# A graph network kernel whose sum over edges scatters one fifth of them: all five fifths sorted and gathered instead

## The edit

- The scatter goes: `SPREAD`, the merging of equal rows, the four DRAM copies, their zero fills and the fold. Layer one sums five sorted groups; GpSimd zeroes `agg` on chip.
- Ahead of the loop stands the first sort by itself. Beside it ScalarE forms the sums and squared deviations of all of `x`, which is loaded to SBUF once, and the weights are turned by TensorE between atoms of the sort, with their copies on ScalarE. The first gather waits for the sort and for ScalarE's last square root.
- The dense work on `x` is spread over layer one's loop: chunk n begins at tile 14 + 28 n, and its steps stand at fixed distances behind it. `x` is loaded a second time for it.
- The scores are computed with nodes along partitions (128 x 16 instead of 8 x 256 elements for each VectorE operation of the softmax), and turned afterwards for the product.
- The weights of layer two are loaded after the last chunk of `x` work.

```diff
-SPREAD = 1
-G1 = GROUPS - SPREAD
+G1 = GROUPS
...
+XFIRST, XPERIOD = 14, 28
+X_SCORE, X_PRODUCT, X_SHIFT, X_DIVIDE, X_TURN, X_WEIGHTED, X_STORE = 6, 7, 12, 17, 20, 26, 32
+X_NORM, X_LOAD = -8, -16
...
@@ sync
-            def edge_load(b):
-                if b >= ESLOTS:
-                    sp.wait_ge(s_m1, 2 * (b - ESLOTS) + 2)
-                sp.dma_start(edge_ring[0:rows_of(b), b % ESLOTS, :, :],
-                             a["edge_attr"][b * EBLK:b * EBLK + rows_of(b) * EB, :].rearrange("(p j) f -> p j f", j=EB)
-                             ).then_inc(s_el[b % ESLOTS], 16)
...
+            for i in range(CBODIES):
+                if i == CBODIES - 1:
+                    sp.wait_ge(s_tail, 2)
+                for n in range(CHB * i, CHB * i + CHB):
+                    x_rows(n, slot2k(x_all, n), s_xl[i])
 
             def x_norm(n):
-                if n >= CHB:
-                    sp.wait_ge(s_tp, n - CHB + 1 + CHB)
-                x_rows(n, slot2k(ring, n % CHB), s_xl[n % CHB])
+                if n:
+                    sp.wait_ge(s_tp, n)
+                x_rows(n, xh, s_xn)
+
+            x_norm(0)
...
-            sp.wait_ge(s_z, 1)
-            for r in range(COPIES):
-                for n in range(sum(FILLS[:r]), sum(FILLS[:r + 1])):
-                    sp.dma_start(agg[:, n * CH:(n + 1) * CH].rearrange("p (j f) -> p j f", j=2),
-                                 aggc_dram[0].rearrange("(c j p) f -> c p j f", p=P, j=2)[n]).then_inc(s_zf[r], 16)
...
+            column_starts(0)
+            stage0 = x_events(("load", X_LOAD), ("store", X_STORE))
+            for g in STAGES[0]:
+                for t in range(TILES):
+                    for what, n in stage0.get((g, t), ()):
+                        if what == "store":
+                            pre_store(n)
+                        elif n:
+                            x_norm(n)
+                    if PLACE_ATOM + 3 in atoms_at(0, g, t):
+                        column_starts(g + 1)
+
+            sp.wait_ge(s_ps, 16 * NW)
+            sp.dma_start(lw1, a["lw1"].rearrange("(k p) f -> p k f", p=P)).then_inc(s_w3, 16)
+            sp.dma_start(wn, a["wn"].rearrange("(k p) f -> p k f", p=P)).then_inc(s_w3, 16)
...
@@ gpsimd
-            for t in range(ETILES):
-                b, j, r = t // EB, t % EB, copy_of(t)
-                if j == 0:
-                    gp.wait_ge(s_ix, b + 1)
-                if j % 2 == 0:
-                    gp.wait_ge(s_mg, t // 2 + 1)
-                if nth_on_copy(t) == 0:
-                    gp.wait_ge(s_zf[r], 16)
-                else:
-                    gp.wait_ge(s_sa[r], 16 * nth_on_copy(t))
-                gp.indirect_dma_start(out=aggc_dram[r][:, :], out_offset=bass.IndirectOffsetOnAxis(ap=idx1[:, b, j:j + 1], axis=0),
-                                      in_=merged[:, t // 2 % MSLOTS, (t % 2) * D:(t % 2 + 1) * D], in_offset=None,
-                                      compute_op=ALU.add).then_inc(s_sa[r], 16)
-            for r in range(COPIES):
-                gp.wait_ge(s_sa[r], 16 * sum(copy_of(t) == r for t in range(ETILES)))
-            gp.sem_inc(s_z, 1)
-            gp.wait_ge(s_a1, 2 + NW)
-            gp.wait_ge(s_ps, 16 * NW)
-
-            def fold_piece(to, by, n):
-                into, off = (aggc_dram[r].rearrange("(p c) f -> p (c f)", p=P)[:, n * PIECE:(n + 1) * PIECE] for r in (to, by))
-                gp.dma_start(into, off, accum_op=ALU.add).then_inc(s_fa, 16)
+            gp.memset(epsilon[:, :], EPS).then_inc(s_tail, 1)
+            gp.memset(slot2k(x_all, NW - 1), 0.0).then_inc(s_tail, 1)
+            gp.wait_ge(s_attv, MC)
+            gp.wait_ge(s_kc, 2)
+            for i in range(CBODIES):
+                gp.memset(agg[:, i * CHB * CH:(i + 1) * CHB * CH], 0.0).then_inc(s_z, 1)
+            gp.wait_ge(s_std, 1)
...
-                    if t % 8 == 7 and g < 2 and n < PIECES:
-                        if g and n == 0:
-                            gp.wait_ge(s_fa, 16 * PIECES)
-                        fold_piece(1, 2 + g, n)
...
@@ scalar
-            for r in range(2):
-                act.dma_start(aggc_dram[r].rearrange("(p c e) f -> p c (e f)", p=P, c=5),
-                              zeros.unsqueeze(1).to_broadcast([P, 5, 10 * D])).then_inc(s_zf[r], 16)
...
+            def x_sums(n):
+                act.wait_ge(s_xl[n // CHB], 16 * CHB)
+                if n % CHB >= 2:
+                    act.wait_ge(s_sum, n - 1)
+                elif n:
+                    act.wait_ge(s_dev, n - n % CHB)
+                for j in range(2):
+                    k = 2 * n + j
+                    r = act.activation(dist[:, (k % 4) * D:(k % 4 + 1) * D], x_all[:, k * D:(k + 1) * D], ACT.Identity,
+                                       accum_out=ss[:, k:k + 1])
+                r.then_inc(s_sum, 1)
...
+            def x_squares(n):
+                act.wait_ge(s_mean, n // CHB + 1)
+                if n % CHB >= 2:
+                    act.wait_ge(s_dev, n - 1)
+                for j in range(2):
+                    k = 2 * n + j
+                    r = act.activation(dist[:, (k % 4) * D:(k % 4 + 1) * D], x_all[:, k * D:(k + 1) * D], ACT.Square,
+                                       bias=mean[:, k:k + 1], accum_out=var[:, k:k + 1])
+                r.then_inc(s_dev, 1)
...
+            def first_stage():
+                for n in range(CHB):
+                    x_sums(n)
+                x_means(0)
+                for n in range(CHB):
+                    x_squares(n)
+                columns_of_vectors()
+                for n in range(7):
+                    turned_weight(n)
+                for i in range(1, CBODIES):
+                    for n in range(CHB * i, CHB * i + CHB):
+                        x_sums(n)
+                        if i == 1 and n % CHB < 5:
+                            (keys_and_values, by_heads, queries, outputs, mixing)[n % CHB]()
+                    x_means(i)
+                    for n in range(CHB * i, CHB * i + CHB):
+                        x_squares(n)
+                act.wait_ge(s_dev, NW)
+                act.wait_ge(s_tail, 2)
+                act.activation(rstd[:, :], var[:, :], ACT.Sqrt, bias=epsilon[:, :], scale=1.0 / D).then_inc(s_std, 1)
                 act.activation(wexp[:, :], vcol[:, 2 * VECS.index("wp"):2 * VECS.index("wp") + 2], ACT.Exp).then_inc(s_we, 1)
+
+            first_stage()
...
+            def scores(n):
+                act.wait_ge(s_sc, n + 1)
+                act.activation(wh[:, :, :], pA[:, 0:2 * HEADS].rearrange("p (j h) -> p j h", j=2), ACT.Identity,
+                               scale=float(DH) ** -0.5).then_inc(s_scv, 1)
+
+            def exponentials(n):
+                act.wait_ge(s_d, n + 1)
+                act.activation(wh[:, :, :], wh[:, :, :], ACT.Exp).then_inc(s_e, 1)
...
+            stage0 = x_quads((norm_relu, X_NORM), (h_out, 0), (scores, X_SCORE), (exponentials, X_SHIFT), (weights_out, X_TURN),
+                              (pre_out, X_WEIGHTED))
...
+                    if first == 0:
+                        for part_of_x, n in stage0.get(q, ()):
+                            part_of_x(n)
...
-            act.wait_ge(s_rank, G1 + 1)
-            act.wait_ge(s_fa, 16 * 2 * PIECES)
-            for n in range(FSLOTS):
-                fold_load(n)
...
@@ vector
+                    if stage == 0:
+                        if (g, t) == (0, 2):
+                            x_factors()
+                        for part_of_x, n in stage0.get((g, t), ()):
+                            part_of_x(n)
...
-            def find_same(b):
-                dve.wait_ge(s_sr, b + 1)
-                if b >= QSLOTS:
-                    dve.wait_ge(s_m1, 2 * (b - QSLOTS) + 2)
-                for j in range(EB):
-                    r = dve.scalar_tensor_tensor(out=same[:, b % QSLOTS, j, :], in0=pt[1][:, j * P:(j + 1) * P],
-                                                 scalar=skey[:, j, b:b + 1], in1=low[:, :],
-                                                 op0=ALU.is_equal, op1=ALU.mult, accum_out=seen[:, j, b:b + 1])
-                r.then_inc(s_same, 1)
...
-            def scores(n):
-                dve.wait_ge(s_sc, n + 1)
-                if n >= 2:
-                    dve.wait_ge(s_a1, n - 1 + 2)
-                at = w9[0:HEADS, n % 2, :]
-                ts(at, pt[0][0:HEADS, 0:WIN], float(DH) ** -0.5, sbias[0:HEADS, :], ALU.mult, ALU.add).then_inc(s_scv, 1)
-                dve.wait_ge(s_scv, n + 2)
-                dve.tensor_tensor(at, at, at, ALU.subtract).then_inc(s_d, 1)
...
+            def x_factors():
+                dve.wait_ge(s_std, 1)
+                pc.do(dve.reciprocal(rstd[:, :], rstd[:, :]))
+                pc.do(dve.tensor_tensor(nmr[:, :], mean[:, :], rstd[:, :], ALU.mult))
+                dve.sem_inc(s_xln, 1)
+
+            def shift(n):
+                dve.wait_ge(s_scv, n + 1)
```

(98 more changed lines are left out.)

570 lines of the change are left out of this document (176 added, 394 removed).

## The program it belongs to

```python
h = relu(layernorm(x))                                   # layer one
agg = zeros_like(x).at[src].add(edge_attr)               # 100000 rows summed by src
q = h @ Wq.T + bq; k = u[0] @ Wk.T + bk; v = u[0] @ Wv.T + bv   # 8 heads of 32
w = softmax(sum(q * k, -1, keepdims=True) / sqrt(32), axis=-1)  # over one element
cond = (w * v).reshape(n, 256) @ Wo.T + bo
x = x + relu(concat([h, agg, cond]) @ W1.T + b1) @ W2.T + b2

h = relu(layernorm(x))                                   # layer two
ht = relu(h @ lW1 + lb1)
msg = sigmoid(exp(wp) * ht[src] + bp)
s = clip(segment_sum(msg, dst), 1e-6, 0.9999999)
c = (log(s / (1 - s)) - bp) / exp(wp)
y = concat([ht, c]) @ Wn + bn
x = x + h + relu(y / max(norm(y), 1e-12))
```

## Where the time went without the edit

| | before |
|---|---|
| time, median of 3 runs | 2620.24 us (2619.07 to 2621.49) |
| span of the profiled execution | 2625.3 us |
| busy PE / DVE / ACT / POOL | 1974.8 / 1911.2 / 1320.0 / 1754.5 us |
| mean granted TensorE clock | 0.902 of full speed |
| moved by DMA | 371.10 MB, 141 GB/s |
| chain that ended last, by engine | PE 41%, DVE 17%, DMA 12%, POOL 11%, issue 11% |

### One profiled run, no edit

How to read it: one execution, slowest core, us unless ns; L and a number is a source line. 1 busy time by engine, 2 the same in 40 slices (tenths; PEclk the granted TensorE clock), 3 DMA queues, 4 the chain that set the end, 5 groups by cost and what they waited for, 6 DMA issues and landing times.

```text
span 2625.3 us, 34327 instructions
## 1 busy us (share of the span) xinstructions
PE 1974.8 (75%) x8533; PEld 1372.0 (52%) x8533; DVE 1911.2 (73%) x4995; ACT 1320.0 (50%) x4349; POOL 1754.5 (67%) x1674
## 2 busy tenths in 40 slices
PE   1389974677867977877898676796897797898884
PEld 0256652445544644644587454564564555575553
DVE  1468882776787798788588578688688689663478
ACT  0145523444744743754436644564564474474565
POOL 1468887777777777777105777777777777777503
PEclk9689986788988998988999798999898999898998
DMA  9989978734643333333365543343333333344445
GB/s 380 280 176 194 195 136 193 179 100 112 163 118 101 107 99 101 105 101 101 106 200 209 180 119 99 111 113 109 111 112 109 110 111 112 111 137 137 118 137 162
DMA packets 182981, 371.10 MB, mean 141 GB/s; under 512 B 33292, under 2 KB 102054, under 8 KB 180213
## 3 DMA queue, kind: packets, MB, share of 16 engines
q0 software_dynamic: 93168, 219.39, 33.8%
q1 hardware_dynamic: 78423, 114.54, 13.5%
q10 hardware_dynamic: 11200, 35.00, 3.5%
HBM read 282.15 MB, written 99.74 MB: 145 GB/s over the span
## 4 chain that ended last, share of the span: by engine, by line
PE 41%; DVE 17%; DMA 12%; POOL 11%; issue 11%; ACT 4%; SPq 3%; DVEq 1%; ACTq 0%; POOLq 0%
PE bank L1514 39%; POOL store L703 10%; DVE agg L1259 7%; DMA store<-in_edge_attr,idx_all 5%; DMA store<-g_table,idx_all 4%; SPq L483 1%; DMA w1bT<-turned_scratch 1%; DVE hits L1186 1%; DVE cum L1143 1%; DVE store L1450 1%; ACT dist L834 1%; POOL agg_copy L677 1%; DMA agg<-in_x 1%; ACT oh L842 1%; ACT store L776 1%
## 5 line engine op out<-in xcount | busy, mean ns | idle before, releaser
L1514 PE MATMUL bank<-store,oh 128*128 (+2 forms) x4610 | 1253.5, 410 | 397.1 <-DMA store<-in_edge_attr,idx_all 115.9
L1514 PEld LDWEIGHTS bank<-store,oh 128*128 128x128 f32 (+1 forms) x4610 | 814.0, 192 | 732.7 <-issue 434.2
L1259 DVE TENSOR_TENSOR agg<-bank,agg 128x256 f32 x1845 | 773.4, 419 | 397.5 <-PE bank L1514 305.9
L703 POOL DMA_INDIRECT store<-g_table,idx_all x785 | 769.4, 980 | 245.9 <-issue 156.3
L842 ACT ACTIVATE oh<-dist 128x128 f32<-128x128 f32 x1845 | 494.7, 302 | 653.9 <-PE bank L1514 628.2
L703 POOL DMA_INDIRECT store<-in_edge_attr,idx_all x628 | 626.0, 997 | 194.3 <-issue 131.3
L834 ACT ACTIVATE dist<-iota,nloc_all 128x128 f32<-128x128 f32 x1845 | 583.1, 387 | 61.8 <-DVE nloc_all L1231 61.8
L677 POOL DMA_INDIRECT agg_copy<-agg x160 | 262.1, 1638 | 154.7 <-ACT agg L799 64.9
L1186 DVE TENSOR_TENSOR hits<-iota,ttab 125x628 f16<-125x628 f16 x360 | 171.7, 477 | 0.0
L1190 DVE TENSOR_TENSOR oh<-hits,v 125x628 f16<-125x628 f16 x360 | 166.4, 479 | 3.2
L1190 DVE TENSOR_TENSOR store<-hits,v 125x628 f16<-125x628 f16 x360 | 165.9, 480 | 3.3
(11 more groups left out here) (211 smaller groups left out, 1926.0 us busy)
## 6 DMA issues: line engine op xcount, KB each, us to landing
agg_copy<-store ACTq DMA_DIRECT2D x4, 6400.0 KB, 38.3
agg<-in_edge_attr SPq DMA_DIRECT2D x39, 512.0 KB, 5.0
agg_copy<-agg_copy POOLq DMA_DIRECT2D x16, 800.0 KB
store<-g_table,idx_all POOLq DMA_INDIRECT x785
store<-in_x SPq DMA_DIRECT2D x48, 256.0 KB, 4.7
store<-in_edge_attr,idx_all POOLq DMA_INDIRECT x628
pre_scratch<-store SPq DMA_DIRECT2D x25, 256.0 KB, 5.3
agg<-agg_copy SPq DMA_DIRECT2D x25, 256.0 KB, 6.8
```

The lines of the kernel that those rows point to most:

```text
L703: gp.indirect_dma_start(out=store[:, at % RING * D:(at % RING + 1) * D], out_offset=None, in_=table_dram, in_offset=bass.IndirectOffsetOnA ...
L1259: dve.tensor_tensor(to, pt[n % TB][:, 0:D], to, ALU.add).wait_op(s_mm, n + 1, "sem-ge").then_inc(s_acc, 1)
L1514: return pe.matmul(o, l, r, start=start, stop=stop, skip_group_check=skip)
```

## On the chip

Change in run time: -3.9%.

| | before | after |
|---|---|---|
| time, median | 2620.86 us (2619.07 to 2624.5, 4 runs) | 2519.22 us (2517.07 to 2520.14, 4 runs) |
| ratio, with its 95% interval | | 0.9614 (0.96 to 0.9628) |
| span of the profiled execution | 2625.3 us | 2518.4 us |
| busy PE / DVE / ACT / POOL | 1974.8 / 1911.2 / 1320.0 / 1754.5 us | 2029.3 / 1911.4 / 1408.4 / 1634.1 us |
| mean granted TensorE clock | 0.902 | 0.918 |

What follows compares the result with a forecast made beforehand. GpSimd's gather issue was taken to pace both loops. From 2625 us, 266 for the earlier first gather and 10 for the dense stretch came off and 196 for more gathers was added: 2545 profiled, 2540 timed, range 2500 to 2590.

Steps and rivals of the forecast that it cites:

- start of the first gather: Stretch ahead of layer one's loop: with one sort alone there, the first gather starts near 160 us, 266 us earlier.
- layer one's gathers: Layer one's loop: 157 more gathers, 785 at 1.31 us, take 1028 us instead of 832, 196 more.
- dense stretch: Between the layers' gather loops, 211 us: 25 additions leave VectorE, at most 21 us, taken as 10 us saved.
- rest: From layer two's first gather at 1469.0 us on: 1156 us, with no change entered in the sum.
- GpSimd's issuing paces the loops: Both gather loops: GpSimd issues one indirect gather per tile, 1.33 us each in layer one, 1.28 in layer two.
- x work spread over the loop rides nearly free: Layer one's loop: x work adds about 95 us to TensorE, 19 per group, yet the gather pace should hold.
- The loop's pace of 1.31 us: Layer one's loop: each of 785 gathers was taken at 1.31 us, 1028 us in all.
- zero fills beside the keys: Head of the kernel: keys load without zero fills beside them after the change; 15 us estimated for the keys.
- The way to end slower that was named: Ahead of and in layer one's loop: gathers start near 220 us, then 1.43 us each; 2695 us timed; slower 0.06.

## Afterwards

### Why the prediction was right, and where it was off

The time was forecast at 2540 us (2500 to 2590) and was 2519.22. The main cause of the gain is that the stretch ahead of layer one's first gather shrank from 425.9 to 142.9 us, while the 157 gathers more in layer one's loop and the x work (the dense work that needs only `x`) put there cost only 185.5 us together. The table goes by the recorded executions, 2625.3 and 2518.4 us long; the medians lie 101.6 us apart.

| term | forecast | measured |
|---|---|---|
| start of the first gather | 160 us, -266 | 142.9 us, -283.0 |
| layer one's gathers | 1028 us, +196 | 1017.7 us, +185.5 |
| dense stretch | -10 | -8.8 |
| rest | 0 | -0.6 |
| sum | -80 | -106.9 |

- **GpSimd's issuing paces the loops: right.** A gather takes 0.99 us on average and the gap after it 0.30; 785 of them fill the loop's 1017.7 us. A further GpSimd instruction per gather added 190 us. With one gather of eight left out 132 us were saved and not 236: layer one's loop then took 192.5 us per group instead of 203.5, and GpSimd waited 58 us beyond its gaps, nearly all of it for TensorE. So a second bound lies 5% below the first.
- **x work spread over the loop rides nearly free: right, and it carries the whole change.** The pace was 1.296 us a gather with it, 1.293 with the x work moved ahead of the loop and 1.287 in the kernel before with the fold left out: 3 to 8 us in all. Done ahead of the loop, one chunk after another, the same work made the kernel 2801.92 us, 7% slower than before, with TensorE granted 0.64 of its clock and 12 us for each chunk. No run kept the scatter and moved the x work alone.
- **The first gather near 160 us: right in kind, 17 us too late.** The forecast added 15 us for the keys, 35 for masks, column starts and their trip through DRAM, 95 to 100 for prefix steps and placement, and 12 for the last steps. They took 18.6, 23.2 (18.6 to 41.8 us), 97.7 and 3.4 us: the two roomy estimates make the difference. The 97.7 fit by two errors that cancel. The placement's 40 batches start every 1.65 us and not every 1.84, since the recorded lengths that were added up overlap: 66 us and not 74. Against that, the 17 prefix steps waited 20 us for TensorE, which the forecast hid in "gaps". That part is luck.
- **The dense stretch: right.** The forecast took off 10 us for the 25 additions of the folded copies, and it was 8.8; with the fold alone left out of the kernel before it was 8.1.
- **The loop's pace of 1.31 us: 1% too high.** The 1.33 us of the kernel before held 24 us of the fold: without it that loop ran at 1.287 us a gather, so 785 x 1.31 carried part of a cost that the change takes away, and left room for the x work's 3 to 8 us.
- **What the forecast did not see.** The softmax's new layout was passed over as a detail inside a loop that VectorE does not bound. Put back to 8 x 256 elements it cost 19 us, and four fifths of what layer one's loop grew by are longer gathers on GpSimd. The forecast also names zero fills beside the keys, where the kernel before waits 39.5 us. With the fills sent behind the keys the first gather moved by 0.1 us only, since a wait of 39.1 us for TensorE came in place of that one. With the scatters left out it came 19 us earlier, and with the scatters gone and the fills late it still came at 399 us. So 27 of the 283 us are seen with the scatters and fills out of the way, in runs that keep the merging of rows and the x work; the remaining 256 us are put down to these two by exclusion. The x work's four large groups of products alone kept TensorE busy 126 of its 270 us there. How the two divide was not measured.

The way to end slower that was named, a bare sort ending near 220 us and a loop at 1.43 us, did not occur. Its first half did in small: the bare sort exposed two waits, column starts queued behind loads of `x` and weights turned between prefix steps. Without them the first gather comes at 125.8 us and the kernel takes 2498.9 us.

### What to carry to other kernels

A loop whose pace is one engine's fixed time per instruction shows it in that engine's timeline, as equal steps with the same small gap whoever the gap is put down to; the chain that ended last named TensorE (40% of the span) and VectorE (28%) here, and GpSimd with 7%. Work that other engines do serially elsewhere is worth moving into such a loop: x work that costs 280 us in front of it, one chunk after another, cost 3 to 8 us inside, and leaving out one gather of eight told how much room is left (5%). An edit that takes out a long wait may only move it: with the fills behind the keys a wait of 39.5 us became one of 39.1 us for another engine, and the time stayed. So look in the new trace for what came in its place before calling the wait harmless.

### What the hardware showed that was not expected

- Fewer columns in TensorE's products made a stretch slower. With most of the merging and x products cut from 256 to 32 columns the granted clock there fell from 0.91 and 1.00 to 0.50 and 0.53, other products lengthened from 411 to 647 ns, and the stretch grew from 426 to 459 us in the recorded execution, the slowest of six; the median time grew by 18 us.
- A gather's issue on GpSimd takes 0.947 us on average away from VectorE operations with both inputs in SBUF, and 1.014 us, at most 1.66, beside them. A plain clearing put ahead of it was partly absorbed: 0.365 us long, it added 0.243.
- GpSimd's clearing of 128 x 2560 elements (2.2 us each, five of them) stretched the sort's integer operation on 125 x 160 elements from 0.24 to 2.34 us on VectorE. With the clearings later it took 0.236.
- Behind the loads of `x` on SyncE's queue a small store to DRAM took 6.9 us; sent after 15 of the 25 loads, when these had landed, it took 1.5 us.
